# One block per layer in a four-layer gated network on eight cores, with the start and the end of a layer moved inside it and new orders of its units

## The chip, the cores and the metric

The kernel runs on the 8 cores of one Trainium2 chip. There are four sequences; two cores share each sequence, and every core computes layers 0 to 2 for all 512 tokens of its sequence and layer 3 for its own 256. Everything is fp32, except for masks in bf16. No core waits for another. The metric is the time on the device, in us, of the slowest core; the kernel before took 1152.32 us (median of 3 runs: 1148.28, 1152.32, 1240.24).

## The reference

The width is 128. Each layer normalises x, runs a sequence mixer s and a gate g on the result, and adds their product to x:

```
xn = layernorm(x)
s  = attention_or_mamba(xn)      # per layer
g  = silu(ffn(xn))
x  = x + s * g
```

- Layer 0 (L0): attention with 16 heads of 64, one key head, its own layernorm of xn with a gain (called xg in the kernel) ahead of the query projection, unit-length queries and keys; a mixture of 8 experts plus a shared one, top 2 by sigmoid, gelu.
- Layer 1 (L1): causal attention with 16 heads of 64 and biases; a mixture of 8 plus 1 experts, silu(a)*b.
- Layer 2 (L2): s is gelu(xn + output of two Mamba halves, one per direction of time); its gate is a small network of six sub-layers, each with local attention and a gelu-gated ffn.
- Layer 3 (L3): attention with narrow heads, and a mixture of 8 experts with gelu, for the core's own 256 tokens.

## The kernel before, in words

A program is a chain of blocks. A block gives each engine (PE, DVE, ACT, POOL, SP) its list of instructions, ordered among the engines by semaphores only. At the end of the scope around a block the semaphores are cleared and all engines meet in a barrier (`scope`, L36 and L37), so nothing of the next block starts before the last instruction of this one has ended, on any engine, DMA issues too.

`run_stages` (L2913) runs `load_stage` (L82), then for each layer `norm_stage` (L106: statistics on DVE, a power on POOL, xn on DVE, four transposes on PE, one copy xnT on ACT), the layer, and `finish_stage` (L2862: s times gate, then x plus that, on DVE; for L3 also the store of the result). L2 consists of two blocks, `l2_ffn_stage` (L1462) and `mamba_output_stage` (L1412: loads the Mamba gates zs, multiplies them with the sums of the scans, multiplies with Wout, adds xn, gelu). That makes 14 blocks. The barriers stand between all of them.

Within a layer there is a prologue (loads of all weights on SP, in the order written; the router's product `logits`, L446; the projections) and then units: each engine has a function `slot(m)` that names its operations with offsets, such as `scores(m + 8)`, and a loop over m. What is not due in a slot emits nothing. The order of each engine is thus that table of offsets; all waits between engines are explicit. A unit of attention runs scores (PE) -> maxima (DVE) -> exps (ACT) -> inverse_sums (DVE) -> scale (POOL) -> turn (PE) -> copy_turned (DVE and ACT) -> pv (PE) -> collect (ACT), and an expert hidden (PE) -> activation (ACT) -> outputs (PE) -> add_up (DVE). `Attention` starts at L154, `Mixture` at L368; its `finish` (L666) takes one silu over the whole gate once the last expert is added. L0 has 32 units of 16 queries, L1 32 units, L2 24 tiles (6 sub-layers of 4) with 32 Mamba scans beside them, L3 16.

L0's prologue on PE is: `logits`, transposes of xg, key and value products, eight query products (L855) two tiles at a time, each followed by sums of squares (ACT and DVE), a power on POOL (L825) and the normalised queries (L987). L1's is: `logits`, then 16 query and key products (L1186), one value product (L1193) behind every second of them. In L3 the keys go through DRAM: L2630 stores them (k_turn), L2633 reads them back in 16 pieces, both on SP behind the loads of the experts.

## Time and profile before

| | |
|---|---|
| time, median of 3 runs | 1152.32 us (1148.28 to 1240.24) |
| time of the profiled execution | 1146.27 us |
| its span, slowest core (core 4) | 1144.5 us (cores 1136.0 to 1144.5) |
| PE busy | 962.7 us, 84% |
| DVE busy | 745.9 us, 65% |
| ACT busy | 700.7 us, 61% |
| POOL busy | 362.7 us, 32% |
| DMA | 71.77 MB, mean 63 GB/s |
| table loads of ACT | 110, 1283 ns each |

Times are us from the start of the span. An instruction's row gives its start, its duration, engine and line, output<-input with the shapes, a count where several were put together, and in brackets how long its engine was idle before it and what ended that. PEclk is the clock that TensorE was granted, as a share of full speed. "<-PEq L37" behind an idle time means that a barrier ended it. L2's 24 tiles lie from about 400 to 999 us, L0's units from 51 to 210, L1's from 257 to 375, L3's from 1047 to 1140.

### The profile page before, as it was taken

What the parts mean: (1) busy time and instruction counts of PE and PEld (TensorE: products, weight loads), DVE (VectorE), ACT (ScalarE), POOL (GpSimd) and SP (SyncE); (2) the same over time, 40 slices, a digit from 0 to 9 for tenths busy, and PEclk for the clock granted to TensorE, in tenths of its full rate; (3) what the DMA queues carried; (4) which work ended last, traced back from release to release, by engine and by line L of the source; (5) the groups of instructions that cost most, each with busy time, mean ns of one, the idle gap of its engine ahead of it and who ended that gap; (6) DMA issues with size and microseconds to landing.
All of it is one profiled execution on the core that took longest, in us unless ns stands there. A gap on an engine that the chain in (4) does not pass through costs nothing. (4 is left out here: it accounts for less than half of the span.)

```text
span 1144.5 us, 22835 instructions; the slowest of 8 cores (1136.0 to 1144.5 us)
## 1 busy us (share of the span) xinstructions
PE 962.7 (84%) x8091; PEld 671.0 (59%) x8091; DVE 745.9 (65%) x1566; ACT 700.7 (61%) x1939; POOL 362.7 (32%) x345
## 2 busy tenths in 40 slices
PE   3789998489999388999999999999999998635997
PEld 2356676235666135676666666666666666533666
DVE  2644554224555568888898888988889895323453
ACT  1456665237776255687767777777777775302674
POOL 1611322102333024544544453454354333110000
PEclk9999999688999678999999999999999998655898
DMA  4300000320000344443553463463464311033000
GB/s 113 110 1 2 1 1 2 86 72 1 1 1 1 96 135 88 107 109 67 100 128 56 101 127 58 98 139 54 71 148 88 55 39 29 1 106 110 1 1 5
DMA packets 36632, 71.77 MB, mean 63 GB/s; under 512 B 11152, under 2 KB 16552, under 8 KB 36520
## 3 DMA queue, kind: packets, MB, share of 16 engines
q1 hardware_dynamic: 36520, 70.31, 27.1%
q8 instruction: 66, 1.08, 0.4%
q14 instruction: 46, 0.38, 0.1%
HBM read 51.16 MB, written 1.05 MB: 46 GB/s over the span
## 5 line engine op out<-in xcount | busy, mean ns | idle before, releaser
L2454 ACT ACTIVATE l2f_p<-ps,l2f_negmax 128x96 f32<-128x96 f32 x384 | 125.4, 338 | 58.9 <-DVE l2f_negmax L2212 58.7
L1914 PE MATMUL ps<-l2f_wqkv,l2f_xsT 128*128 128x512 f32 x288 | 143.3, 621 | 1.0 <-DMA l2f_b<-L_ffn_b_dram 1.0
L64 ACT ACT_TABLE_LOAD x110 | 141.1, 1283 | 3.9 <-PEq L37 2.0
L274 POOL TENSOR_TENSOR l_p<-l_p,l_rinv 128x256 f32<-128x256 f32 (+18 forms) x64 | 74.7, 1168 | 210.6 <-DVE l_rinv L268 210.6
L1757 POOL TENSOR_TENSOR l2f_cosd<-l2f_cosd,l2f_rn 128x1024 f32<-128x1024 f32 x48 | 91.3, 1902 | 137.0 <-DVE l2f_cosd L2205 130.1
L261 ACT ACTIVATE l_p<-ps,l_negmax 128x128 f32<-128x128 f32 (+27 forms) x160 | 79.3, 501 | 56.8 <-DVE l_negmax L245 55.7
L1801 POOL TENSOR_TENSOR l2f_p<-l2f_p,l2f_rinv 128x384 f32<-128x384 f32 x96 | 80.7, 841 | 76.4 <-DVE l2f_rinv L2220 76.4
L1951 PE MATMUL ps<-l2f_kT,l2f_qT 64*64 64x96 f32 x1536 | 86.2, 253 | 0.0
L1951 PEld LDWEIGHTS ps<-l2f_kT,l2f_qT 64*64 64x64 f32 x1536 | 67.7, 135 | 22.2 <-issue 22.2
L2454 ACT ACTIVATION_READ_ACCUMULATOR l2f_p<-ps,l2f_negmax 128x1 f32 x384 | 77.8, 203 | 0.0
L245 DVE TENSOR_REDUCE l_negmax<-ps 128x2 f32<-128x256 f32 (+22 forms) x80 | 60.9, 761 | 24.9 <-PE ps L231 19.3
L1914 PEld LDWEIGHTS ps<-l2f_wqkv,l2f_xsT 128*128 128x128 f32 x288 | 50.2, 194 | 44.3 <-issue 37.2
L1986 PEld LDWEIGHTS ps<-l2f_pT,l2f_vw 96*64 96x64 f32 x1536 | 53.7, 140 | 32.3 <-issue 18.2
L1986 PE MATMUL ps<-l2f_pT,l2f_vw 96*64 96x64 f32 x1536 | 67.1, 231 | 4.1 <-DVE l2f_pT L2229 3.8
L1409 POOL TENSOR_TENSOR mamba_ysum<-mamba_ysum,mamba_dBx 128x512 f32<-128x512 f32 x32 | 43.1, 1348 | 85.8 <-issue 68.2
L2212 DVE TENSOR_REDUCE l2f_negmax<-ps 128x4 f32<-128x384 f32 x96 | 52.8, 550 | 26.7 <-PE ps L1951 26.7
L2184 DVE TENSOR_TENSOR l2f_cosd<-ps,l2f_rot 128x1024 f32<-128x1024 f32 x48 | 57.8, 1203 | 13.7 <-ACT l2f_sq L2408 13.5
L2229 DVE COPY l2f_pT<-ps 96x512 f32<-96x512 f32 x96 | 65.0, 677 | 0.0
L301 PEld LDWEIGHTS ps<-ident,l_p 128*128 128x128 f32 x406 | 48.4, 146 | 27.4 <-issue 20.9
L312 ACT COPY l_pT<-ps 128x128 f32<-128x128 f32 (+3 forms) x80 | 34.6, 433 | 48.4 <-PE ps L301 47.9
L301 PE MATMUL ps<-ident,l_p 128*128 128x128 f32 x406 | 63.6, 282 | 0.6 <-POOL l_p L274 0.6
L592 PE MATMUL ps<-l_w,l_h 128*128 128x128 f32 x416 | 54.0, 290 | 9.4 <-ACT l_h L581 4.3
(266 smaller groups left out, 2156.1 us busy)
## 6 DMA issues: line engine op xcount, KB each, us to landing
mamba_rows<-mamba_low_rank SPq DMA_DIRECT2D x64, 256.0 KB, 7.0
l2f_wqkv<-L_ffn_Wqkv_dram SPq DMA_DIRECT2D x18, 512.0 KB, 10.4
l2f_vw<-l2f_vt SPq DMA_DIRECT2D x24, 384.0 KB, 4.2
l_w<-L_w_dram SPq DMA_DIRECT2D x10, 768.0 KB, 11.3
l2f_vw<-l2f_vt SPq DMA_DIRECT2D x24, 256.0 KB, 3.6
l2f_wo<-L_ffn_Wo_dram SPq DMA_DIRECT2D x6, 512.0 KB
l2f_vw<-l2f_vt SPq DMA_DIRECT2D x18, 128.0 KB, 2.3
l2f_w<-L_ffn_W_dram SPq DMA_DIRECT2D x6, 344.0 KB
```

Source lines behind the costliest of these rows:

```text
L64: self.nc.scalar.preload_act_table_set(name)
L245: self.nc.vector.tensor_reduce(self.negmax[:, n], self.score_banks(n), AX_X, ALU.max, negate=True).then_inc(self.negmax_ready, 1)
L261: ins = self.nc.scalar.activation(self.p[:, n % self.bufs, h, 0:nk], s[:, h], ACT.Exp, bias=self.negmax[:, n, h:h + 1], accum_out=self.row ...
L274: self.nc.gpsimd.tensor_tensor(self.p[:, n % self.bufs, :, 0:nk], self.p[:, n % self.bufs, :, 0:nk], self.rinv[:, n].unsqueeze(2).broadcas ...
L301: ins = self.nc.tensor.transpose(self.g.ps[:, self.TURN_BANK + h, c * P:(c + 1) * P], self.p[:, n % self.bufs, h, c * P:(c + 1) * P], self ...
L1757: nc.gpsimd.tensor_tensor(heads, heads, rn[:, k].unsqueeze(2).broadcast_to([P, HEADS, DH]), ALU.mult).then_inc(rotated[k], 1)
L1801: nc.gpsimd.tensor_tensor(p[:, i % 2], p[:, i % 2], rinv[:, s, cols].unsqueeze(2).broadcast_to([P, QUAD, KW]), ALU.mult).then_inc(scaled, 1)
L1914: ins = nc.tensor.matmul(g.ps[:, 2 * (k % 2) + hf], xsT[:, WINDOW + t * P:WINDOW + (t + 1) * P], wqkv[:, d % SLOTS, k * HD + hf * 512:k * ...
L1951: ins = nc.tensor.matmul(out[rows, c * KW:(c + 1) * KW], qT[rows, pair, t % 2, j * QB:(j + 1) * QB], kT[rows, pair, w * QB:w * QB + KW], s ...
L1986: ins = nc.tensor.matmul(g.ps[hf * DH:(hf + 1) * DH, 6, c * QB:(c + 1) * QB], vw[:, (QBS * t + j) % (2 * QBS), col:col + DH], pT[:, i % 2, ...
L2229: nc.vector.tensor_copy(pT[:, i % 2].rearrange("p c q -> p (c q)"), g.ps[0:KW, 5]).then_inc(pT_copied, 1)
L2454: ins = nc.scalar.activation(p[:, i % 2, c], g.ps[:, 4, c * KW:(c + 1) * KW], ACT.Exp, bias=negmax[:, s, col:col + 1], accum_out=rowsum[:, ...
```

## The change

Each layer is one block. A new class `Begin` is called first by every engine within the layer's block: for L0 it loads x and the constants, for the others DVE starts with s*gate and the addition to x; then follows the norm as it was, on all engines. `load_stage`, `norm_stage`, `finish_stage` and `mamba_output_stage` are gone; 4 blocks are left. SP issues the layer's loads as soon as the block begins. The Mamba output goes into L2's slots of the last tile (`o_gate`, `o_product`, `o_residual`, `o_gelu`), with zs loaded into weights' space that is free by then. L3's finish and store lie in L3's block, by token tile, and its silu on ACT stands behind the last exps instead of behind all slots. `Mixture.finish` takes one silu per token tile (4, in L3 2). In L0 DVE computes the attention's own row xg ahead of the router (`mix.begin_route`), and `mix.logits` and `router_activation` follow it; the attention's weights load ahead of the router's. In L1 the value products start behind the first eight projections. All `slot` tables of L0 to L3 have new orders and offsets.

The core of the diff:

```diff
+class Begin:
+        if self.k == 0:
             dve.memset(g.neghalf[:], -0.5)
-            dve.wait_ge(landed, 48)
+            dve.wait_ge(self.x_loaded, 16)
+        else:
+            nc.vector.tensor_tensor(g.s[:], g.s[:], g.gate[:], ALU.mult).then_inc(self.prod_done, 1)
+            dve.wait_ge(self.prod_done, 1)
+            nc.vector.tensor_tensor(g.x[:], g.x[:], g.s[:], ALU.add).then_inc(self.x_ready, 1)
...
-        act.wait_ge(self.added, self.E * self.tiles)
-        gate = self.acc[:, 0:self.tiles]
-        self.nc.scalar.activation(gate, gate, ACT.Silu)
+        for t in range(self.tiles):
+            act.wait_ge(self.added, (self.E - 1) * self.tiles + t + 1)
+            self.nc.scalar.activation(self.acc[:, t], self.acc[:, t], ACT.Silu).then_inc(self.final, 1)
...
         def _(pe):
-            mix.logits(pe)
+            begin.tensor(pe)
...
             ins.then_inc(xg_turned, 1)
+            mix.logits(pe)
...
-                if i % 2 == 1:
+                if i >= 2 * PAIRS - 2 * TILES:
 
                     pe.wait_ge(v_loaded, 64)
-                    t, half = i // 4, i // 2 % 2
-                    if i // 2 - 1 > 0:
-                        pe.wait_ge(v_copied, i // 2 - 1)
+                    j = i - (2 * PAIRS - 2 * TILES)
+                    t, half = j // 2, j % 2
+                    if j - 1 > 0:
+                        pe.wait_ge(v_copied, j - 1)
...
+                if m == M - 2:
+                    sp.wait_ge(y_ready, (DEPTH - 1) * TILES)
+                    sp.dma_start(o_zs, mb.gates).then_inc(o_zs_loaded, 16)
...
-    for k, layer in enumerate(LAYERS):
-        norm_stage(g, f"n{k}")
+    for layer in LAYERS:
         layer(g)
-        finish_stage(g, k)
```

How rows move is shown at three places. The first is the start of the program on PE, up to the transposes of the first normalised queries. ps is PSUM, ident the identity of a transpose, l_w the experts, l_qn normalised queries, l_kd the keys and l_rw the router's weights per token. Before:

```order
L446 MATMUL ps<-l_wg,xnT 128x8 x4
L835 MATMUL ps<-ident,l_xg 128x128 x4
L841 MATMUL ps<-l_wkv,l_xb 128x128
L844 MATMUL ps<-l_null_kv,ident 128x128
L841 MATMUL ps<-l_wkv,l_xb 128x128 x4
L855 MATMUL ps<-l_wq,l_xgT 128x512 x4
L862 MATMUL ps<-ident,l_kd 128x128 x5
L855 MATMUL ps<-l_wq,l_xgT 128x512 x2
L877 MATMUL ps<-ident,l_qn 128x128 x8
L855 MATMUL ps<-l_wq,l_xgT 128x512 x2
L520 MATMUL ps<-ident,l_rw 9x128 x4
L877 MATMUL ps<-ident,l_qn 128x128 x16
```

and of the change:

```order
L143 MATMUL ps<-ident,xn 128x128 x4
L848 MATMUL ps<-ident,l_xg 128x128 x4
L453 MATMUL ps<-l_wg,xnT 128x8 x4
L855 MATMUL ps<-l_wkv,l_xb 128x128
L858 MATMUL ps<-l_null_kv,ident 128x128
L855 MATMUL ps<-l_wkv,l_xb 128x128 x4
L869 MATMUL ps<-l_wq,l_xgT 128x512 x6
L876 MATMUL ps<-ident,l_kd 128x128 x5
L869 MATMUL ps<-l_wq,l_xgT 128x512 x2
L891 MATMUL ps<-ident,l_qn 128x128 x8
L527 MATMUL ps<-ident,l_rw 9x128 x4
L891 MATMUL ps<-ident,l_qn 128x128 x16
```

The logits (l_wg) stand behind the transposes of l_xg, six query products (l_wq) ahead of the keys' transposes instead of four, and the block entry between the transposes of xn and the rest is gone. On DVE, in the same place, from the sums of squares (l_ss) on; l_top to l_rw are the router's choice. Before:

```order
L972 TENSOR_REDUCE l_ss<-l_sq 128x8 x2
L976 TENSOR_SCALAR l_ss<-l_ss 128x16
L996 TENSOR_TENSOR l_kd<-l_kraw,l_rn 128x5x64 x2
L972 TENSOR_REDUCE l_ss<-l_sq 128x8 x2
L976 TENSOR_SCALAR l_ss<-l_ss 128x16
L987 TENSOR_TENSOR l_qn<-ps,l_rn 128x512 x2
L490 MAX l_top<-l_pr 128x8 x4
L493 MAX_INDEX l_idx<-l_top,l_pr 128x8 x4
L495 CAST l_idxf<-l_idx 128x32
L505 TENSOR_TENSOR l_pick<-l_iota,l_idxf 128x32 x2
L509 TENSOR_TENSOR l_pick<-l_pick,l_top 128x32 x2
L512 TENSOR_TENSOR l_rw<-l_pick 128x4x8
```

and of the change:

```order
L987 TENSOR_REDUCE l_ss<-l_sq 128x8 x2
L991 TENSOR_SCALAR l_ss<-l_ss 128x16
L497 MAX l_top<-l_pr 128x8 x4
L500 MAX_INDEX l_idx<-l_top,l_pr 128x8 x4
L502 CAST l_idxf<-l_idx 128x32
L512 TENSOR_TENSOR l_pick<-l_iota,l_idxf 128x32 x2
L516 TENSOR_TENSOR l_pick<-l_pick,l_top 128x32 x2
L519 TENSOR_TENSOR l_rw<-l_pick 128x4x8
L987 TENSOR_REDUCE l_ss<-l_sq 128x8 x2
L991 TENSOR_SCALAR l_ss<-l_ss 128x16
L1002 TENSOR_TENSOR l_qn<-ps,l_rn 128x512 x2
L1011 TENSOR_TENSOR l_kd<-l_kraw,l_rn 128x5x64 x2
```

The router's choice moved between the first and the second pair of sums of squares, and the keys (l_kd) behind the first normalised queries.

The second place is PE in L1 from the router's product on, with l_wq, l_wk and l_wv the query, key and value weights. Before:

```order
L446 MATMUL ps<-l_wg,xnT 128x8 x4
L1186 MATMUL ps<-xnT,l_wq 128x512
L1186 MATMUL ps<-xnT,l_wk 128x512
L1193 MATMUL ps<-l_wv,xnT 128x512
L1186 MATMUL ps<-xnT,l_wq 128x512
L1186 MATMUL ps<-xnT,l_wk 128x512
L1193 MATMUL ps<-l_wv,xnT 128x512
L1186 MATMUL ps<-xnT,l_wq 128x512
L1186 MATMUL ps<-xnT,l_wk 128x512
L1193 MATMUL ps<-l_wv,xnT 128x512
```

and of the change:

```order
L453 MATMUL ps<-l_wg,xnT 128x8 x4
L1209 MATMUL ps<-xnT,l_wq 128x512
L1209 MATMUL ps<-xnT,l_wk 128x512
L1209 MATMUL ps<-xnT,l_wq 128x512
L1209 MATMUL ps<-xnT,l_wk 128x512
L1209 MATMUL ps<-xnT,l_wq 128x512
L1209 MATMUL ps<-xnT,l_wk 128x512
L1209 MATMUL ps<-xnT,l_wq 128x512
L1209 MATMUL ps<-xnT,l_wk 128x512
L1209 MATMUL ps<-xnT,l_wq 128x512
L1217 MATMUL ps<-l_wv,xnT 128x512
L1209 MATMUL ps<-xnT,l_wk 128x512
```

The first value product was the third product and is now the tenth. The third place is PE at the end of L2 and the start of L3: l2f_w are the ffn's weights, l2f_xn its input, mamba_wout the Mamba output's weights. Before:

```order
L2025 MATMUL ps<-l2f_xnT,l2f_w 128x128 x2
L2025 MATMUL ps<-l2f_xnT,l2f_w 85x128
L2045 MATMUL ps<-l2f_w,l2f_hid 128x128 x3
L1481 UNCONDITIONAL_BRANCH
L1442 UNCONDITIONAL_BRANCH
L1448 MATMUL ps<-mamba_wout,l2o_y 128x64 x8
L1415 UNCONDITIONAL_BRANCH
L141 UNCONDITIONAL_BRANCH
L145 MATMUL ps<-ident,xn 128x128 x4
L109 UNCONDITIONAL_BRANCH
L2640 UNCONDITIONAL_BRANCH
L2643 MATMUL ps<-xnT,l_wqkv 128x512
```

and of the change:

```order
L2011 MATMUL ps<-l2f_ym,l2f_step_down 128x64
L2041 MATMUL ps<-mamba_wout,l2f_wqkv 128x64 x8
L2018 MATMUL ps<-ident,l2f_xn 128x128
L2022 MATMUL ps<-l2f_xnT,l2f_w 128x128 x2
L2022 MATMUL ps<-l2f_xnT,l2f_w 85x128
L2022 MATMUL ps<-l2f_xnT,l2f_w 128x128 x2
L2022 MATMUL ps<-l2f_xnT,l2f_w 85x128
L2055 MATMUL ps<-l2f_w,l2f_hid 128x128 x3
L1460 UNCONDITIONAL_BRANCH
L2689 UNCONDITIONAL_BRANCH
L143 MATMUL ps<-ident,xn 128x128 x4
L2693 MATMUL ps<-xnT,l_wqkv 128x512
```

The eight products with mamba_wout stand ahead of the last tile's ffn, behind the last shift (l2f_step_down), and of the six branches at ends and entries of blocks two are left.

## Rows read from the trace of the kernel before

**Rows 1.** The page: busy time and share of each engine, and instructions

```profile
PE 962.7 (84%) x8091; PEld 671.0 (59%) x8091; DVE 745.9 (65%) x1566; ACT 700.7 (61%) x1939; POOL 362.7 (32%) x345
```

**Rows 2.** Windows: us, busy PE, PEld, DVE, ACT, POOL, granted clock, DMA share, GB/s

```profile
52.00:80.00 28.00, 22.41 (x157) 14.80 (x156) 11.81 (x38) 16.47 (x47) 3.78 (x8) 1.00 0.00 1
...
500.00:900.00 400.00, 375.04 (x3780) 269.66 (x3775) 357.72 (x644) 299.44 (x941) 181.93 (x185) 1.00 0.47 92
```

**Rows 3.** Timeline of core 4, start to L0's first exponentials (start, us, engine, ...)

```profile
6.36 0.87 DVE L125 BATCH_NORM_STATS2 n_stats<-x 128x6 f32<-128x128 f32 x4 [0.70 <-PEq L37]
...
8.85 1.12 DVE L133 TENSOR_SCALAR xn<-x,n_mv,n_rstd 128x128 f32<-128x128 f32 x4 [1.14 <-POOL n_rstd L139]
...
11.85 0.87 DVE L938 BATCH_NORM_STATS2 l_stats<-xn 128x6 f32<-128x128 f32 x4 [1.88 <-PEq L37]
...
20.75 1.11 DVE L949 TENSOR_SCALAR l_xg<-xn,l_mv,l_rstd 128x128 f32<-128x128 f32 x4
...
25.97 4.89 PE L855 MATMUL ps<-l_wq,l_xgT 128*128 128x512 f32 x8
...
30.79 5.94 POOL L825 TENSOR_TENSOR l_rn<-l_ss,neghalf 128x16 f32<-128x16 f32 x2 [1.31 <-DVE l_ss L976]
...
46.41 4.37 POOL L826 MEMSET l_p<- 128x5120 f32 x1
...
51.45 0.32 ACT L261 ACTIVATE l_p<-ps,l_negmax 128x66 f32<-128x66 f32 x1 [1.04 <-DVE l_negmax L245]
```

**Rows 4.** Timeline, the end of L0 to the last value product of L1

```profile
207.93 0.63 ACT L671 ACTIVATE gate<-gate 128x512 f32<-128x512 f32 x1 [3.79 <-DVE gate L604]
209.68 0.69 DVE L2875 TENSOR_TENSOR s<-s,gate 128x512 f32<-128x512 f32 x1 [1.78 <-PEq L37]
...
217.25 0.33 SPq L426 DMA_DIRECT2D l_wg<-L_wg_dram  x1
...
232.45 2.08 PE L1193 MATMUL ps<-l_wv,xnT 128*128 128x512 f32 x2 [3.73 <-DMA l_wo<-L_attn_Wo_dram]
...
252.72 1.02 PE L1193 MATMUL ps<-l_wv,xnT 128*128 128x512 f32 x2
```

**Rows 5.** Timeline, the start of L2 on SP and PE

```profile
382.86 0.33 SPq L1679 DMA_DIRECT2D l2f_wo<-L_m_Win_dram  x1
...
401.43 0.50 PEld L1914 LDWEIGHTS ps<-l2f_wqkv,l2f_xsT 128*128 128x128 f32 x2 [1.12 <-DMA l2f_wqkv<-L_ffn_Wqkv_dram]
...
424.02 0.50 PE L1945 MATMUL ps<-l2f_band,identb 128*128 128x384 bf16 x1
```

**Rows 6.** Timeline, the Mamba output to the first scores of L3

```profile
1004.77 3.68 PE L1448 MATMUL ps<-mamba_wout,l2o_y 128*128 128x64 f32 x16 [6.36 <-DVE l2o_y L1437]
...
1018.51 0.34 SPq L2619 DMA_DIRECT2D l_wqkv<-L_attn_qkv_weights_dram  x1
...
1026.82 0.33 SPq L2630 DMA_DIRECT2D k_turn<-l_kF  x1
...
1040.43 5.53 SPq L2633 DMA_DIRECT2D l_kT<-k_turn  x16
...
1047.41 0.69 PE L231 MATMUL ps<-l_kT,l_qz 32*128 32x64 f32 x4 [6.53 <-DMA l_kT<-k_turn]
```

**Rows 7.** Timeline, the end of L3

```profile
1137.97 0.20 ACT L2606 COPY s<-ps 32x64 f32<-32x64 f32 x1 [3.00 <-PE ps L2601]
...
1141.83 0.41 SPq L2883 DMA_DIRECT2D out<-s  x1
```

**Rows 8.** POOL groups by form: busy us, mean ns, idle; two memsets

```profile
L1174 POOL MEMSET l_p<- 128x4096 f32 x1 | 3.5, 3512 | 3.0 <-POOLq L37 3.0
L2638 POOL MEMSET l_p<- 128x3072 f32 x1 | 2.7, 2657 | 3.3 <-POOLq L37 3.3
```

**Rows 9.** One line of L2 on DVE: duration ns min/median/max, first and last start

```profile
L2174 DVE TENSOR_SCALAR l2f_ss<-l2f_ss x48: 174/578/1459, 409.4 to 945.0; 128x16 f32<-128x16 f32 x48
```

**Rows 10.** Groups of DVE by form: the scans of Mamba in L2

```profile
L1394 DVE TENSOR_TENSOR_SCAN mamba_hs<-mamba_dA,mamba_dBx 128x512 f32<-128x512 f32 x32 | 43.0, 1345 | 0.0
```

## What the change should do to the time

> **What bounds the kernel now.** I read the page first: PE is busy for 84% of the span, DVE for 65%, ACT for 61% [rows 1]. That is a mean over stages that differ, so the table of windows came next. Over the middle of L2 PE is busy for 375.0 of 400 us at a granted clock of 1.00 and DVE for 357.7 [rows 2]: what the seams do cannot touch this stretch, and an order can win at most the 6% that PE is idle. L0 between 52 and 80 us is looser, 22.4 of 28 us [rows 2]. Then I read the timeline at each seam, where PE is mostly idle, to see which wait ends last there.
>
> At the start, the second layernorm waits for a block entry [rows 3], its result xg is taken at 20.75, and the query products start at 25.97. Each pair of query tiles then needs a power on POOL of 2.97 us (two in 5.94). Four of them run from 30.79 to 46.4, so POOL is idle for 15.6 - 4 x 2.95 = 3.8 us among them, and the first exponentials start at 51.45 [rows 3]. At the end of L0 the gate's silu ends at 208.56, DVE goes on at 209.68, L1's loads are issued from 217.25 on, and PE gets the values' weights 15.2 us later, after an idle 3.73 us [rows 4]. L2's first q/k product stands 18.6 us behind its block's first load and is released by its weights, and the scores 22.6 us behind that [rows 5]. L3's scores stand 28.9 us behind the first load: the store of the keys is issued at 8.3 us, its read-back at 21.9, and PE waits for it for 6.53 us [rows 6]. From the last copy of L3 to the store's issue it is 3.86 us [rows 7].
>
> The sum is made against the profiled execution's own time, 1146.3 us, 1.8 over its span. The runs shown have their median at 1152.3 and their lowest at 1148.3, 2 to 6 us above it, so I add 3 us at the end.
>
> **The change, part by part.**
>
> *L0's start, -10.* The statistics wait for x alone and for no barrier: 4.5 instead of 6.36, an estimate, since x is the first of three loads (-1.9). DVE's idle 1.88 us ahead of the second layernorm goes too, and 0.45 us of casts stand there instead, so its statistics start at about 8.6 instead of 11.85 [rows 3]. xg no longer stands behind the router's product and the scales' load. From the statistics to xn it was 2.5 us [rows 3]; with 2.7 for the same chain xg starts at about 11.3 instead of 20.75, the transposes, logits (1.9) and key products follow, and the queries start at about 17.9 instead of 25.97, -8.1. With six products ahead of the keys' transposes and the router's choice in the cover of a power, POOL's idle 3.8 us falls to about 1.3, the shortest gap of the trace, -2.5. Together -10.6, taken as -10. If the loads land later than that, 3 us come back: -12 to -7.
>
> *L0's units, -3.* DVE takes maxima(n+1) ahead of inverse_sums(n); before, the later unit's maxima sat behind a wait for this unit's exponentials. PE's idle 5.6 of 28 us [rows 2] is what this can win at the start, later stretches have less; the tables also change distances that may cost. Bounds -7 and +3, nearer to the gain.
>
> *L0 to L1, -12.* Barriers, entries and the norm's place are gone: the loads are issued when the silu has ended and one barrier (1.1 us, 208.56 to 209.68 [rows 4]) is over, at 209.7 instead of 217.25, -7.5. What lay before the loads, the finish and the norm, now lies beside them. It is 217.25 - 209.68 = 7.6 us less three entries of about 0.7, so xnT is ready 5.7 us after the block starts, where l_b used to land at +3.7; logits follow, and the first projection starts at +8 instead of +7.7. Of the 24 projections eight come before the first value product, some 7 us of PE's work, so the values' weights (+15.2) are there and the 3.73 us go. The last product then ends at 240 to 242 instead of 253.7, -12; bounds -13 and -9.
>
> *L1's units, +2.* Exponentials, transposes and pv stand one or two slots further apart, both hidden products of an expert adjacent, and the silu six instead of four units behind. PE was near full here, so little can be won, and each of 9 experts may wait up to 1 us: -1 to +9, and +2 as the nearer value.
>
> *L1 to L2, -9.* The loads move forward by 7.4 as in L1, and the first product stays 18.6 us behind them, since it waits for weights [rows 5]. The Mamba prologue is spread differently over the slots; I give it 1.6 of the 22.6 us up to the scores. Bounds -11 and -6.
>
> *L2's tiles, 0.* The steady order is almost the same. The two scans now follow each other, 1.35 us each [rows 10], ahead of a maxima; the powers of Mamba stand elsewhere. Bounds -10 and +10.
>
> *L2 to L3, -16.* L2's last ffn product ended at 998.4, 6.36 us ahead of 1004.77, and L3's block started 20.1 us later [rows 6]. Gone are the Mamba output's block, with its load of zs and its 3.68 us of products, the finish, the norm and four entries. What is left behind 998.4 is an addition and the silu (1.0), one barrier (1.1 as at L0's end) and what the output's work costs within the last tile: its 16 matmuls take 3.68 us at the lower clock, of which I put 2.0 into PE's wait for the last tile's statistics and leave 1.7, plus 0.2 for gelu on ACT. That makes 1002.4 instead of 1018.5, -16.1; the cost within the tile may be 0 to 3. The keys' product then waits for xnT instead of own_tokens, 1.4 us later than before relative to the block, but the store's landing at +21.9 is, I take it, set by the experts' loads queued ahead of it (issued up to +7.6), and doesn't move. If it is a fixed time behind its issue instead, the term is -14.7.
> The Trainium skill ("DMA: Bandwidth & Descriptors", Queues, rings and completion order) says that SP owns one row of rings, whose descriptors each DMA engine consumes in order; by it the store's landing hangs on the bytes ahead, the -16.1; a free-standing store would make it -14.7. The 13.6 us between the two issues [rows 6] agree with the former and don't prove it.
>
> *L3's units, -3.* Six hidden products instead of three run ahead of the scores, within the idle 6.53 us, at about 1.2 us each: 3.6 us of PE's work at the lower clock leave the path. Bounds -6 and +1.
>
> *The end, -2.* Silu runs beside the last unit, two tile stores overlap, and a barrier is gone, of 3.86 us [rows 7]. Bounds -3 and -1.
>
> Sum: -10 - 3 - 12 + 2 - 9 + 0 - 16 - 3 - 2 = -53. 1146.3 - 53 + 3 = 1096 us.
>
> **The rivals.**
>
> *A lock between POOL and DVE, 1102.* In the new blocks POOL's memset of l_p (3.51 us in L1, 2.66 in L3 [rows 8]) follows the norm's power at once, beside DVE's four xn instructions. In the trace of before xn takes 1.11 us with POOL idle [rows 3]. For it: a small tensor_scalar of L2 varies from 174 to 1459 ns [rows 9], so something holds it up at times. Were xn held until the memset ends, the path would grow by 3.5 + 2.7, about 6 us. Against it: nothing here shows which neighbour did it.
> The Trainium skill ("SBUF — State Buffer", Who interferes with whom) has it that tensor_scalar in a two-port mode and a GpSimd instruction exclude each other for the whole instruction; by that rule this rival's 1102 is the time.
>
> *The loads bound the seams, 1111.* If DMA landings move with less than the issue (each seam's weights compete with the norm for nothing, but L3's read-back, L0's scales and L1's output weights stay later), L0 keeps 5 of its 10, L1 gives back its 3.7, L2 and L3 3 each: +15.
>
> *The orders lose, 1120.* If the new tables cost 1 us per tile of L2, 24 us come back. PE has 6% idle there, 1.4 us per tile, so this means that a chain through maxima, exponentials and scale sets the tile.
> *The other side:* DVE's two scans (2 x 1.35 us [rows 10]) put maxima(m - 1, 0) off, ACT's exponentials and PE follow in every tile, and nothing takes it up: at 3.5 us per tile +84, 1180. It decides from 53 / 24 = 2.2 us per tile on. Against it: only 16 tiles have scans, and DVE has a tenth of its time free.
>
> *The orders win, 1072.* Half the PE idle of L2 (some 18 us) and of L0 (6) goes.
>
> *The change does little, 1139.* If each seam is bound by a chain that the barriers only covered, what goes is ten boundaries of blocks at 0.7 to 1.3 us, some 10 us.
>
> **How the numbers follow.** Chances: forecast 0.60 (its own range 1084 to 1108), the lock 0.10, the loads 0.08, the orders win 0.07, the orders lose 0.09, little 0.04, slower 0.02. The range 1076 to 1121 holds the first three and most of the next two. 2% of 1152 is 23 us, about what a measurement of this kernel tells from no change: under 1129 lie the first four and 0.08 of "the orders lose", 0.93; within 2% its rest and "little", 0.05; slower, 0.02.
>
> **What would show it.** L0's query products at about 18 us and exponentials near 41. L1's first load within 1.5 us of L0's last silu, no idle over 1 us ahead of the first value product. The scores of L2 about 40 us behind its block's first load. L3's first load 3 to 4 us behind L2's last ffn product, its read-back's issue 22 us behind that. xn at 1.1 us beside the memset (at 3 to 4 the lock holds). Windows of L2's middle with PE at 93 to 95%; 1 us more or less per tile makes the forecast wrong by 24. It would also be wrong if the seams' gaps stay as long as before with other names on the releasers.

## The result, and the profile after

The changed kernel takes 0.951 of the time before (95% interval 0.937 to 0.964). In some runs the cores of one die show a lower granted clock and the time is some per cent longer; the ratios leave such runs out, so of the changed kernel's four 1086.9 and 1099.0 us count, 1106.9 and 1197.9 don't. On 1150.3 us, the median before, that is 1094 us; the forecast was 1096. The profiled execution took 1099.0 us with a span of 1097.2 on core 5, but the eight cores now lie apart, 1073.0 to 1097.2, where before they lay at 1136.0 to 1144.5.

From the page of the changed kernel, the row that answers to [rows 1]:

```profile
span 1097.2 us, 22615 instructions; the slowest of 8 cores (1073.0 to 1097.2 us)
PE 972.0 (89%) x8091; PEld 685.1 (62%) x8091; DVE 748.9 (68%) x1568; ACT 698.2 (64%) x1944; POOL 365.2 (33%) x345
```

PE has the same 8091 matmuls and is 9 us busier on this core than before, so the gain is idle time, and part of the busy time is a lower clock (below).

The timeline of core 5 at the start, for [rows 3]:

```profile
3.71 0.87 DVE L121 BATCH_NORM_STATS2 l_n_stats<-x 128x6 f32<-128x128 f32 x4 [2.78 <-DMA x<-x_tokens]
...
10.20 1.11 DVE L961 TENSOR_SCALAR l_xg<-xn,l_mv,l_rstd 128x128 f32<-128x128 f32 x4 [1.13 <-POOL l_rstd L834]
...
17.20 4.19 PE L869 MATMUL ps<-l_wq,l_xgT 128*128 128x512 f32 x8
...
24.88 2.90 POOL L838 TENSOR_TENSOR l_rn<-l_ss,neghalf 128x16 f32<-128x16 f32 x1 [0.68 <-DVE l_ss L991]
25.45 3.54 PE L869 MATMUL ps<-l_wq,l_xgT 128*128 128x512 f32 x4 [4.07 <-DVE l_qn L1002]
...
30.63 2.90 POOL L838 TENSOR_TENSOR l_rn<-l_ss,neghalf 128x16 f32<-128x16 f32 x1 [2.85 <-DVE l_ss L991]
...
34.83 2.90 POOL L838 TENSOR_TENSOR l_rn<-l_ss,neghalf 128x16 f32<-128x16 f32 x1 [1.30 <-DVE l_ss L991]
...
42.13 0.32 ACT L267 ACTIVATE l_p<-ps,l_negmax 128x66 f32<-128x66 f32 x1 [0.24 <-POOL l_p L839]
```

The query products start at 17.2 instead of 26.0, but the gaps between the powers on POOL did not shrink: the third pair of query products (25.45) waits 4.07 us until DVE has read the first pair out of its PSUM banks, which DVE can only do behind the first power, so the third power starts 2.85 us behind the end of the second.

The same core from L0's last silu to L1's first projection, for [rows 4]:

```profile
191.51 1.08 ACT L678 ACTIVATE gate<-gate 128x128 f32<-128x128 f32 x4 [3.01 <-DVE gate L611]
193.76 0.33 SPq L433 DMA_DIRECT2D l_wg<-L_wg_dram  x1
...
197.65 3.51 POOL L1196 MEMSET l_p<- 128x4096 f32 x1
197.73 4.08 DVE L129 TENSOR_SCALAR xn<-x,l_n_mv,l_n_rstd 128x128 f32<-128x128 f32 x4 [1.12 <-POOL l_n_rstd L149]
...
204.81 2.05 PE L1209 MATMUL ps<-xnT,l_wq 128*128 128x512 f32 x2
```

SP issues the loads 1.17 us behind the silu (191.51 + 1.08 to 193.76). But the four xn take 4.08 us instead of 1.11, from POOL's clearing of l_p on. And from the Mamba output to L3's scores, for [rows 6] (the store and its read-back are k_turn and l_kT):

```profile
966.87 1.65 PE L2055 MATMUL ps<-l2f_w,l2f_hid 128*128 128x128 f32 x6 [0.96 <-DVE l2f_hid L2279]
968.55 0.29 DVE L2304 TENSOR_TENSOR gate<-ps,l2f_ymb 128x128 f32<-128x128 f32 x1 [1.74 <-PE ps L2055]
968.88 0.63 ACT L2575 ACTIVATE gate<-gate 128x512 f32<-128x512 f32 x1 [3.37 <-DVE gate L2304]
970.92 0.35 SPq L2656 DMA_DIRECT2D l_wqkv<-L_attn_qkv_weights_dram  x1
...
974.91 3.22 DVE L129 TENSOR_SCALAR xn<-x,l_n_mv,l_n_rstd 128x128 f32<-128x128 f32 x4 [1.14 <-POOL l_n_rstd L149]
...
982.31 0.33 SPq L2673 DMA_DIRECT2D k_turn<-l_kF  x1
992.65 8.04 SPq L2676 DMA_DIRECT2D l_kT<-k_turn  x16
...
1002.27 0.69 PE L237 MATMUL ps<-l_kT,l_qz 32*128 32x64 f32 x4 [0.96 <-DMA l_kT<-k_turn]
```

L3's first load is issued 4.05 us behind the start of the row of L2's last ffn product, where it was 21.8 us on the core shown ahead. The store of the keys is issued 3 us later than before relative to the block (11.4 against 8.3 us), and yet the read-back comes at 21.7 against 21.9: that agrees with the loads issued ahead as the cause, and keys_first below shows it. Between the last copy (1092.98) and the out store (1093.94) 0.96 us are left of the 3.86 in [rows 7].

With the start of the same instructions read from the timelines of all eight cores, this is where the time went. Each number is the median over the cores of one stretch in us, from the start of one row to the start of the next, and the second column is the first experiment below, the new blocks with all old orders. A median hides where cores go two ways, in L2 and in L3; the text below says where.

| stretch | before | new blocks, old orders | changed |
|---|---|---|---|
| start to L0's query products | 26.6 | 17.3 | 17.3 |
| to L0's first exponentials | 25.5 | 25.5 | 25.3 |
| to L1's first load | 166.0 | 158.4 | 151.6 |
| to L1's first projection | 9.6 | 11.1 | 11.1 |
| to the last value product | 27.2 | 25.3 | 22.7 |
| L1's first scores to L2's first load | 125.5 | 117.9 | 113.0 |
| to L2's first q/k product | 18.7 | 21.3 | 19.5 |
| to L2's first scores | 22.6 | 22.8 | 20.3 |
| to L2's last ffn product | 567.0 | 574.1 | 572.0 |
| to L3's first load | 21.6 | 4.1 | 4.1 |
| L3's first load to its first scores | 29.4 | 29.6 | 30.2 |
| L3's scores to the store of out | 89.9 | 92.1 | 86.4 |

### The profile page after: what moved, and what is told of

It reads as the page before. It is cut to its first block and busy times, and to the rows that moved or that the text cites. A ratio compares the mean times of both kernels' runs of the same rounds, so it can differ in the third digit from the quotient of the medians.

```text
span 1097.2 us, 22615 instructions; the slowest of 8 cores (1073.0 to 1097.2 us)
## 1 busy us (share of the span) xinstructions
PE 972.0 (89%) x8091; PEld 685.1 (62%) x8091; DVE 748.9 (68%) x1568; ACT 698.2 (64%) x1944; POOL 365.2 (33%) x345
## 3 DMA queue, kind: packets, MB, share of 16 engines
q8 instruction: 66, 1.08, 0.4%
## 5 line engine op out<-in xcount | busy, mean ns | idle before, releaser
L2485 ACT ACTIVATE l2f_p<-ps,l2f_negmax 128x96 f32<-128x96 f32 x384 | 125.5, 340 | 51.9 <-DVE l2f_negmax L2224 51.5
L1911 PE MATMUL ps<-l2f_wqkv,l2f_xsT 128*128 128x512 f32 x288 | 150.3, 647 | 1.1 <-ACT l2f_xsT L2432 0.8
L1948 PE MATMUL ps<-l2f_kT,l2f_qT 64*64 64x96 f32 x1536 | 90.4, 261 | 0.0
L1948 PEld LDWEIGHTS ps<-l2f_kT,l2f_qT 64*64 64x64 f32 x1536 | 71.4, 141 | 25.7 <-issue 25.7
L1911 PEld LDWEIGHTS ps<-l2f_wqkv,l2f_xsT 128*128 128x128 f32 x288 | 51.7, 200 | 45.7 <-issue 41.4
L307 PE MATMUL ps<-ident,l_p 128*128 128x128 f32 x406 | 68.1, 289 | 0.0
L1961 PE MATMUL ps<-ident,l2f_p 128*96 128x128 f32 x384 | 63.4, 291 | 4.0 <-POOL l2f_p L1797 4.0
L307 PEld LDWEIGHTS ps<-ident,l_p 128*128 128x128 f32 x406 | 47.6, 146 | 21.1 <-issue 18.9
L2217 DVE TENSOR_TENSOR l2f_cosd<-l2f_cosd,l2f_swp 128x1024 f32<-128x1024 f32 x48 | 59.1, 1230 | 2.5
```

What stands on the lines that cost most here:

```text
L307: ins = self.nc.tensor.transpose(self.g.ps[:, self.TURN_BANK + h, c * P:(c + 1) * P], self.p[:, n % self.bufs, h, c * P:(c + 1) * P], self ...
L1911: ins = nc.tensor.matmul(g.ps[:, 2 * (k % 2) + hf], xsT[:, WINDOW + t * P:WINDOW + (t + 1) * P], wqkv[:, d % SLOTS, k * HD + hf * 512:k * ...
L1948: ins = nc.tensor.matmul(out[rows, c * KW:(c + 1) * KW], qT[rows, pair, t % 2, j * QB:(j + 1) * QB], kT[rows, pair, w * QB:w * QB + KW], s ...
L1961: ins = nc.tensor.transpose(g.ps[0:KW, 5, c * P:(c + 1) * P], p[:, i % 2, c], g.ident[:])
L2485: ins = nc.scalar.activation(p[:, i % 2, c], g.ps[:, 4, c * KW:(c + 1) * KW], ACT.Exp, bias=negmax[:, s, col:col + 1], accum_out=rowsum[:, ...
```

## The experiments

**Old orders in the new blocks.** All thirteen slot tables of before, and L1's value products where they were:

```diff
-                if i >= 2 * PAIRS - 2 * TILES:
+                if i % 2 == 1:
-                    j = i - (2 * PAIRS - 2 * TILES)
+                    j = i // 2
-                turn_weights(m + 7)
-                outputs(m + 2)
-                pv(m)
...
+                turn(m - 6, 0)
+                turn(m - 6, 1)
+                turn_weights(m + 1)
...
```

> The changed kernel with the slot tables of the kernel before in all four layers and the value products of L1 behind every second projection: blocks, start, finish and the Mamba output as in the change. If the seams bring what the forecast gave them (10 + 12 + 9 + 16 + 2, less 4 for the value products and 2 for L0's powers), the time is 43 us under before, about 1104 to 1108, and the stretches between the first scores and the last output of each layer are as long as before. If the orders bring a good part (L0 7 us and L1 5 us, as the changed trace says, and L2 costs 5), the stretch L0 is 7 us and L1 5 us longer than in the changed kernel and L2's 5 us shorter. If the changed tiles of L2 are longer for another reason, the beginning of the block or the clock, L2's stretch stays at 572 us on the median core.

Measured: ratio 0.968 (0.966 to 0.970), 1112.3 us, and the middle column of the table. So the blocks brought 3.2% (37 us) and the orders 1.7% (0.968 less 0.951, 20 us), the latter with an uncertainty as wide as the change's interval. The stretches are sharper: L0's is 6.8 us longer with the old tables on the median core, L1's 4.8.

**Old orders in L2 alone.** The four tables of L2:

```diff
-                project(m, 2)
-                m_project(m + 1, 1)
-                m_low_rank(m, 1)
...
+                mix(m - 3)
+                scores(m - 2, 2)
+                m_low_rank(m - 1, 0)
...
```

> The changed kernel with the slot tables of before in L2 alone (the Mamba output's parts beside the last tile's ffn as in the change). From the first scores to the last ffn product L2 takes 572.0 us on the median core in the changed kernel and 567.0 before. If the new tables cost this, 567 plus what the output's products cost, 568 to 570. If the output's work in the last tile is the cost, it stays near 572. By the forecast, which gave the tables nothing, within 2 us of the changed kernel.

Measured: ratio 0.951 (0.946 to 0.957), as the changed kernel. With L2's old tables the q/k product comes at 21.1 and the scores 23.0 us later (19.5 and 20.3 with the new), and then the stretch to the last ffn product is 568.5 instead of 572.0. Between the 8th and the 16th tile, on cores at full clock, eight tiles take 184.9 us by the old tables and 183.7 by the new ones in every trace (first matmul of the shift to that of the shift eight tiles on). So the new tables win 0.15 us per tile and about 4 us at the start, of which 2 to 3 are used up before the first shift (38.2 us from the scores, 35.5 with the old tables). The rest of what makes the stretch longer lies in the last tiles and goes with the granted clock, not with the tables. From the 16th shift to the 24th and from there to the last ffn product it took 176.2 and 8.8 us on core 7 of the changed kernel, at a clock of 0.98 between 925 and 945 us, and 180.0 and 10.5 on core 0, at 0.84. With L2's old tables it was 176.0 and 8.8 on the core at 1.00 and 181.3 and 10.5 on three at 0.83; in the kernel before, 176.0 to 181.3 and 8.9 to 9.3. The output's products, 1.95 us at 958.51 on core 5, stand in that last piece, and at the higher clock they cost nothing there: 8.8 us with them, 8.9 before without them.

**Clearing behind the normalisation.**

```diff
             begin.gpsimd(pool)
+            pool.wait_ge(begin.xn_ready, NT)
             nc.gpsimd.memset(at.p[:], 0.0).then_inc(at.p_zeroed, 1)
```

> The changed kernel, but POOL waits in L1 and L3 until the four xn are written before it clears l_p. In the changed kernel the first of L1's four xn takes 3.50 us and ends with the clearing of 3.51 us, and L1's first projection starts 11.05 us behind the block's first load. If the two hold each other off (the lock), the four xn take 1.1 us again in both layers, L1's first projection starts at about 8 to 8.5 us, and L3's store of the keys is issued at about 9.2 us instead of 11.4. L1's scores then come 3 us earlier. In L3 nothing more is won if the experts' loads ahead of it set when the store lands (read-back still issued at 21.7), 2.2 us if the store takes a fixed time. Time: -3 to -5 us against the changed kernel. If the long xn has another cause, such as the loads that land at the same time, it stays at 3.5 us and the time is the same.

The timeline of its core 0, at L1's start:

```profile
198.22 1.12 DVE L129 TENSOR_SCALAR xn<-x,l_n_mv,l_n_rstd 128x128 f32<-128x128 f32 x4 [1.12 <-POOL l_n_rstd L149]
...
199.39 3.51 POOL L1197 MEMSET l_p<- 128x4096 f32 x1 [1.21 <-DVE xn L129]
...
203.10 2.08 PE L1210 MATMUL ps<-xnT,l_wq 128*128 128x512 f32 x2 [0.69 <-DMA l_bk<-L_attn_bk_dram]
```

The xn take 1.12 us again: the two did hold each other off. The single instructions of the changed kernel, from the trace's view of line 129 on core 5, say the same:

```profile
L129 DVE TENSOR_SCALAR xn<-x,l_n_mv,l_n_rstd x12: 328/379/3503, 6.2 to 977.8; 128x128 f32<-128x128 f32 x12
```

One of them lasted 3.50 us against a median of 0.38. In L0 the two don't hold each other off in the same way: a shorter clearing on POOL (L832, 0.63 us from 6.11) starts just ahead of the four xn at 6.20, and they take 1.19 us; why isn't shown. Of the 3.0 us this gives back in L1, 1.5 are won (first projection at 9.5 us on the median core instead of 11.05), since now the bias l_bk is the last to arrive. In L3 the store goes out at 9.2 instead of 11.4 and the scores come 1.9 us earlier, but L3 as a whole is not shorter in this trace: from the scores to the store of out it took 91.7 us on five cores, 88.1 and 89.0 on two and 82.3 on one (how L3 differs between cores is in the last section). The time is not settled by this kernel's own runs (1087.8, 1088.6, 1137.9, 1177.7 us).

**Where the store of the keys stands among the loads.** One group of three experts ahead of the store, one behind it, one behind the read-back:

```diff
+            mix.load_experts(sp, "L3", 0, 1)
             sp.wait_ge(kF_ready, 1)
             sp.dma_start(kd, kF[:]).then_inc(kd_stored, 16)
+            mix.load_experts(sp, "L3", 1, 2)
             sp.wait_ge(kd_stored, 16)
...
+            mix.load_experts(sp, "L3", 2)
```

> The changed kernel, but in L3 SP issues only the first group of three experts ahead of the keys' store, the second behind it and the third behind the read-back. In the changed kernel the store is issued 11.4 us behind the block's first load, the read-back at 21.7, and the scores start at 30 to 31. If the bytes of the loads ahead hold the store up, it lands within about 4 us, the read-back is issued at about 15 to 17 and the scores start at 23 to 26: 5 to 8 us less, of which some is lost again if the hidden products then wait for their weights. If the store takes a fixed time of about 10 us, nothing moves.

SP's queue on core 1 of this kernel:

```profile
962.43 0.35 SPq L2656 DMA_DIRECT2D l_wqkv<-L_attn_qkv_weights_dram  x1
...
973.83 0.33 SPq L2673 DMA_DIRECT2D k_turn<-l_kF  x1
974.20 0.43 SPq L445 DMA_DIRECT2D l_w<-L_w_dram  x1
974.67 0.45 SPq L446 DMA_DIRECT2D l_w<-L_w_dram  x1
975.99 7.76 SPq L2677 DMA_DIRECT2D l_kT<-k_turn  x16
```

The store is done in 2.15 us instead of 9.9: the loads queued ahead of it held it up. The read-back then took up the time won, and the scores still start 30.1 us behind the first load. The ratio is 0.946 (0.944 to 0.949), 1087.6 us, not to be told from the change. The next two kernels tell why. Both remaining groups behind the read-back:

> The changed kernel, but in L3 only the first group of experts is loaded ahead of the keys' store, and the other two groups behind the read-back. With one group between store and read-back the store landed in 2.2 us instead of 9.9, but the read-back then took 16.6 us instead of 9.4. If the bytes ahead in SP's queue are all there is to it, store and read-back now take 2.2 and 3 to 5 us and the keys are there 17 to 19 us behind the block's first load. PE still has six hidden products in front of the scores, which end at 30, so the scores start at 29 to 30.5 and the time is the same within 1 us. If the read-back with its 16 small pieces is slow by itself, it stays above 9 us.

Store 2.05 us, scores at 30.2 us: the same with no load at all in between, and PE waits for nothing ahead of them, so its six hidden products in front of the scores set their start, as expected. Then the experts one slot later, on three engines:

```diff
-                hidden(m + 4, 1)
+                hidden(m + 3, 1)
-                outputs(m + 3)
+                outputs(m + 2)
-                hidden(m + 5, 0)
+                hidden(m + 4, 0)
```

> As keys_ahead, and the experts of L3 one slot later on PE, DVE and ACT, so that four hidden products lie in front of the first scores instead of six. If those products are the next wait, the scores start at 26 to 27 us behind the block's first load instead of 30.4, and 3 us are won, unless the later experts lose them at the end (gelu and outputs one slot later: up to +2). Against the kernel before: 3 us less than the changed kernel, if the clock of L3's first 20 us is as before.

The scores start at 26.7 us on the median core, as expected, and from the scores to the store it is 87.5 us on all eight cores. L3 as a whole takes 114.0 to 114.9 us, where in the changed kernel it took 112.5 to 112.8 on four cores and 120.5 to 123.0 on the other four. So beside that trace it wins 6 to 8 us on one half and loses 1.5 to 2 on the other. Ratio 0.949 (0.940 to 0.958), not to be told from the change.

**Three parts undone at once**, in three layers: the router ahead of xg in L0 (loads, product, choice), the value products of L1 where they were, and L3's silu behind all slots.

```diff
+            mix.logits(pe)
             pe.wait_ge(xg_ready, TILES)
...
-                if i >= 2 * PAIRS - 2 * TILES:
+                if i % 2 == 1:
...
-                finish(m - 11)
...
+            mix.finish(act)
```

> The changed kernel with three parts undone, each in a stretch of its own. L0: the router's loads, product and choice ahead of xg again, tables as in the change. The router's last load then is issued 2.5 us later than the attention's and xg waits behind z: query products at about 20 to 21 us instead of 17.3, +3, all of it still there at the first exponentials. If the loads set the start anyway, 17.3 stays. L1: value products behind every second projection: first projection to last value product 25 to 27 us instead of 22.7 (values' weights late by 2 to 4 us). If the start at +11 has given the weights time, 22 to 23 us. L3: the silu behind all slots of ACT: 1.3 to 1.7 us more from the last units to the store, or nothing if the last copy was waited for anyway.

L0's start on core 5 of this kernel:

```profile
8.97 1.87 PE L453 MATMUL ps<-l_wg,xnT 128*128 128x8 f32 x8 [0.67 <-ACT xnT L156]
...
12.04 1.10 DVE L964 TENSOR_SCALAR l_xg<-xn,l_mv,l_rstd 128x128 f32<-128x128 f32 x4
...
17.26 3.52 PE L869 MATMUL ps<-l_wq,l_xgT 128*128 128x512 f32 x4
```

xg comes 1.8 us later than with the change (12.04 against 10.20), and the query products start at 17.26 against 17.20: the router's product, 1.87 us, now runs while PE would wait for xg, where in the change it stands behind it. The first exponentials start as early too, 42.6 us on the median core against 42.8. So the order of the two is worth nothing. The value products behind every second projection cost 1.6 us on the median core (24.4 instead of 22.7), and this too is two cases: nothing on four cores (22.1 to 22.5), 4 to 5 us on the others (26.3 to 28.1), where the wait of before is back, here on core 1:

```profile
212.86 2.07 PE L1217 MATMUL ps<-l_wv,xnT 128*128 128x512 f32 x2 [3.51 <-DMA l_wo<-L_attn_Wo_dram]
```

The late silu costs 1.6 (84.1 and 92.1 us from scores to store on the two kinds of cores, against 82.6 and 90.3).

**Two causes by name.** In L0 DVE's inverse_sums ahead of maxima again; in L1 ACT's old table alone.

```diff
+                inverse_sums(m + 5)
                 maxima(m + 6)
...
-                inverse_sums(m + 5)
...
-                collect(m - 19)
-                exps(m - 14)
-                silu(m - 20)
-                copy_second(m - 17)
+                exps(m - 15)
+                silu(m - 19)
+                collect(m - 18)
+                copy_second(m - 16)
```

> The changed kernel with two orders undone, each in a stretch of its own. L0: DVE takes inverse_sums ahead of maxima again, which is what the forecast named as the cause of the gain there. From the first exponentials to L1's first load it is 151.6 us in the changed kernel and 158.4 with all old tables. If that one place is the cause, about 158; if the tables' other distances are, 151 to 153. L1: ACT's old table alone (exponentials one slot, copies and silu one unit earlier in the row). From the scores to L2's first load it is 113.0 us in the changed kernel and 117.9 with all old tables. If ACT's order brings the gain, 117 to 118; if the distances of PE and DVE do, 113 to 114.5.

L0's stretch is 151.8 us: DVE's order of these two is not the cause. L1's is 198.0, 85 us longer than with the new table and 80 longer than with all old ones. What PE waited for there on core 3, by the view of the waits (us in all, times, longest):

```profile
PE ps L232 <- ACT l_p L267: 54.3, 28, 3.8
PE ps L307 <- DVE l_pT L318: 3.8, 2, 1.9
```

In nearly every unit (28 of 32) the scores wait for exponentials of which they need the bank: ACT's table can't be set back without PE's. Which distance brings L1's gain this run doesn't say.

**One operation of L0 on PE.** hidden ahead of the turns instead of behind them:

```diff
                 pv(m)
+                hidden(m + 5)
                 turn(m + 1, 0)
...
-                hidden(m + 5)
                 bias_product(m + 3)
```

> The changed kernel with one operation of L0's PE table moved: hidden stands ahead of the two transposes of the probabilities instead of behind them, so that only the next scores lie between a unit's transposes and its product with the values, as in the kernel before; DVE and ACT as in the change. With all old tables PE waits for the copies of the turned probabilities 3.2 us in seven waits and for ACT's gelu 3.8 us, and L0's units take 158.4 us instead of 151.6. If the distance from the transposes to the product is the cause, those waits come back and the stretch takes 154 to 158 us. If the lead over the gelu is, it stays at 151.6 to 152.5.

The stretch takes 159.2 us (one trace; 159.2 on seven cores, 159.9 on one): this one place is worth all of L0's gain of 6.8, and more. But not for the wait named. The first waits of PE in L0's units on core 3, before, with the change, and with hidden ahead:

```profile
PE ps L592 <- ACT l_h L581: 4.3, 5, 1.2
PE ps L331 <- DVE l_pT L312: 3.2, 7, 0.7
PE ps L557 <- DVE gate L604: 1.6, 4, 0.7
```

```profile
PE ps L599 <- ACT l_h L588: 2.8, 3, 1.2
PE ps L599 <- DVE l_h L577: 1.7, 4, 0.9
PE ps L564 <- DVE gate L611: 1.3, 2, 0.7
```

```profile
PE ps L564 <- DVE gate L611: 5.0, 8, 1.0
PE ps L599 <- ACT l_h L588: 2.1, 3, 0.9
```

The product with the values (L331, now L337) waited for DVE's copy of the turned probabilities seven times; with the change it doesn't, since hidden (two matmuls of 512 columns, about 1 us) stands between. With hidden ahead that wait does not come back to the top of the list either; instead hidden itself waits for the bank that DVE's addition to the gate still reads, eight times. All of PE's waits in the stretch add up to 8.2 us with the change and to 14.4 with hidden ahead, so they hold 6.2 of the 7.6 us. I read it so that the place works from both sides: it gives DVE time to add, and then DVE time to copy. That reading is argued from the lists; no run changes one side alone.

**The best version found, twice.** keys_ahead4 and the late clearing together:

> As keys_ahead4, and POOL clears l_p in L1 and L3 only behind the four xn. L1's scores 2 us earlier as in late_zero, L3's store of the keys at 9.2 us instead of 11.4 and its scores at 24.5 instead of 26.5: 4 us less than keys_ahead4 and 5 to 7 less than the changed kernel, about 1086. If L3's prologue is bound by the products between them, only L1's 2 us.

Scores of L3 at 23.9 us, L1's start 1.8 us earlier, and the cores span 1062.9 to 1075.4 us.

Then once more, on one chip with the changed kernel:

> The same kernel as combo, for its interval beside the changed kernel. By the medians over the cores of the stretches it is 2.0 us shorter in L1's start and 7.2 in L3 than the changed kernel, 9 us in all, of which the cores that had L3's higher clock anyway win 3 and 2: ratio to before about 0.940 against 0.950, undisturbed runs near 1078.

> The changed kernel itself on the same chip as combo_again: undisturbed runs at 1085 to 1090 us, the others up to 1110 by cores whose clock stays at 0.81 into L2; its stretches as in the first trace within 0.1 us where the clock is full (151.6, 113.0 and 183.7 us for eight tiles of L2).

The combination: ratio 0.943 (0.939 to 0.947), median 1082.8 us; the changed kernel: 0.946 (0.943 to 0.950), median 1089.1. By these intervals the two can't be told apart. By stretches they can: L3 as a whole 109.5 to 112.2 us on all cores against 112.5 to 123.7, and L1's start 1.4 us shorter. Much of that gain doesn't show in the time: L3 is now nearly the same on all cores, and L2 sets which core is slowest (565.2 to 573.7 us from its scores to its last ffn product in the combination's trace). The changed kernel's second trace agrees with its first within 0.1 us in L0's units (151.6), L1's (113.0) and, on the cores at full clock, L2's eight tiles (183.8).

## Why the prediction was right, and where it wasn't

The total was right: 1096 forecast, 1094 by the ratio. That it came so near is in part luck: L0's and L1's units won 11.6 us where the sum had 1, and L2's tiles (+5.0 for 0), L3 up to its last copy (+0.4 for -3) and the way from L0 to L1 (-10.6 for -12) gave 9.8 back. Term by term:

- **L0's start, -10:** measured -9.3 - 0.2. Right in size. The query products came at 17.3 (forecast 17.9), since x landed at 3.7 and not 4.5; beside the median core of before, 26.6, that is 9.3 earlier and not 8.1. But the -2.5 from POOL's gaps did not come: the term left out that the third pair of products needs the banks of the first. What the sum gave to xg standing ahead of the router was wrong in its cause: undone, it costs nothing.
- **L0's units, -3:** too small, -6.8. The stretch to L1's first load fell by 14.4, of which 7.6 is the seam (the old-orders kernel) and 6.8 the orders. I named the place of maxima on DVE; it is the place of hidden on PE.
- **L0 to L1, -12:** -7.6 for the earlier loads as forecast (-7.5), then +1.5 to the first projection and -4.5 in the projections (2.6 of it from orders and the values' place, by old_orders; 1.6 from the place alone, by parts_undone), together -10.6. The idle time ahead of the value products went as forecast, by their place and by the later start. The step that failed is "xnT is ready 5.7 us after the block starts", and with it the first projection at +8: xnT was ready at 9.3 (203.04 less 193.76), 3.0 of it by the lock between POOL and DVE, and the projection came at +11.05; without the lock it still comes at +9.5, when l_bk lands. The lock was a rival at 0.10 with a price of 3.5 + 2.7. Its mechanism is there; what it costs is 1.5 us at L1's first projection and 1.9 at L3's first scores, since loads come right behind, and of the latter no run shows anything in the time.
The Trainium skill ("SBUF — State Buffer", Who interferes with whom) has tensor_scalar in a two-port mode and a GpSimd instruction exclude each other for the whole instruction. The trace agrees in L1, 3.50 us for an instruction that otherwise takes 0.38, beside a memset of 3.51, and it disagrees in L0, where the memset of 0.63 us that started first did not hold xn up.
- **L1's units, +2:** wrong in sign, -4.8. The step "PE was near full here, so little can be won, and each of 9 experts may wait up to 1 us" read PE as full, and it wasn't: for the same 938 matmuls PE was busy for 112.3 us and idle for 5.8 with the old orders (core 4), and busy for 108.7 and idle for 4.3 with the new ones. So most of the gain lies in what the trace counts as busy time. Which of the distances brings it no run shows.
- **L1 to L2, -9:** -7.6 for the seam (in the stretch above), then -1.5 to the scores: -9.1. The sum is as forecast; its parts aren't, since the first product moved 0.8 us back and the scores 2.3 forward. Inside it the orders won 4 and the new block lost 3.
- **L2's tiles, 0:** eight tiles in the middle 1.2 us shorter, so -0.15 each; the whole stretch +5.0 on the median core, within the bounds. Of it 2.9 come before the first shift, which doesn't follow the earlier scores, and the last tiles add up to 4 on cores at the lower clock.
- **L2 to L3, -16:** -17.6 from the last ffn product to L3's first load. The output's products, for which the sum left 1.7, cost nothing at the higher clock and up to 1.7 at the lower, so -17.6 to -15.9. The read-back is issued 21.2 us behind the first load on the median core (before 21.9), as forecast by the loads ahead in the queue. That was argued; keys_first showed it, 2.15 instead of 9.9 us.
- **L3's units, -3:** the six hidden products run ahead of the scores as the step had it, but they don't fit into the wait: they fill it, and the scores start 0.9 us later behind the first load (30.2 against 29.4). From the scores to the last copy it is 85.5 us on the median core against 86.0, -0.5, and that is a mean of two: -4.4 on four cores and +3.3 or more on the others, by the granted clock at both ends of the layer (last section). How much of the -4.4 the six products give, no run shows. The -3.5 of the table's row holds the next term.
- **The end, -2:** the last copy to the store fell from 3.86 to 0.96, -2.9, of which 1.7 is the silu's place.

The rivals on the other side did not come: two scans in a row cost L2's tiles nothing.

## What to carry to other kernels

A barrier between stages costs more than its own microsecond when loads are issued behind it: here the blocks without seams were worth 7.6 us up to the first load at each of two seams, and the norm then ran beside the loads (at L1 1.5 us of the 7.6 went again by the clearing beside it). Look at what a merged stage brings side by side: an instruction that hid in its own block, such as a clearing on POOL, can hold up DVE on the path, and a small store can stand behind megabytes of loads on its queue. Orders written by hand are one set over all engines; ACT's table alone set back cost 85 us, and one operation on PE out of place 7.6.

## What the runs showed of the hardware

The granted clock makes several times out of one program. Windows of the changed kernel in L2, columns as in [rows 2], first of core 5, then of core 7 in the same execution:

```profile
430.00:480.00 50.00, 49.23 (x435) 35.94 (x433) 38.27 (x73) 34.97 (x109) 21.54 (x24) 0.81 0.34 85
...
450.00:451.00 1.00, 1.00 (x3) 0.45 (x2) 1.00 (x3) 0.46 (x3) 0.56 (x1) 0.81 1.05 378
...
530.00:580.00 50.00, 49.23 (x432) 35.83 (x428) 40.05 (x75) 34.82 (x110) 23.15 (x25) 0.81 0.42 98
```

```profile
430.00:480.00 50.00, 47.80 (x498) 35.37 (x495) 43.18 (x81) 39.88 (x123) 23.45 (x25) 1.00 0.37 100
```

0.81 is neither of the clock's two levels (1.00 is 2.4 GHz, 0.50 is 1.2), and not a mean of stretches at one and at the other either: it stands in every window from 422 to 582 us, down to those of 1 us. Four matmuls of 512 columns (L1911) take 2.39 us in it and 1.98 on core 7. In 50 us core 5 does 432 to 435 matmul records where core 7 does 468 to 498, and from its first shift to the eighth it takes 174.2 us instead of 159.7: 14.5 us, more than any term of the sum but one. It explains the spans of 1094.5 and 1097.2 on cores 4 and 5. It came in five of the thirteen traces with new blocks, on two or four cores, always on both of a pair (0 and 1, 2 and 3, 4 and 5, 6 and 7) while the other pair of the same die could stay at 1.00, and not in the one trace of before. In the 5 us before it, 417 to 422, PE was busy throughout on core 5 as on core 7, at 1.00 and 0.99; what sets it off stays open.

L3 goes two ways as well. Windows from the changed kernel, core 7 and then core 4, from the first scores on:

```profile
987.00:992.00 5.00, 4.13 (x24) 3.75 (x23) 1.33 (x4) 1.98 (x5) 0.00 (x0) 0.65 0.00 0
992.00:997.00 5.00, 3.90 (x23) 2.18 (x24) 2.40 (x8) 2.60 (x4) 0.00 (x0) 1.00 0.00 0
```

```profile
1001.00:1006.00 5.00, 4.13 (x24) 3.83 (x23) 1.32 (x4) 1.98 (x5) 0.00 (x0) 0.65 0.00 0
1006.00:1011.00 5.00, 4.39 (x16) 2.34 (x16) 1.76 (x5) 2.02 (x3) 0.00 (x0) 0.70 0.00 0
1011.00:1016.00 5.00, 4.74 (x27) 4.15 (x26) 1.51 (x6) 1.28 (x5) 0.00 (x0) 0.62 0.00 0
```

Five microseconds of the same 24 matmuls, and then one core goes on at full clock and the other is low for most of the next ten, which puts it 2.5 us back. Through the middle of the layer both keep step at 1.00, and at the end they part again, by another 5 us. Core 4, and then core 7 at the same place behind its scores:

```profile
1071.00:1076.00 5.00, 5.00 (x42) 4.06 (x41) 2.68 (x6) 2.23 (x6) 0.00 (x0) 1.00 0.01 3
1076.00:1081.00 5.00, 4.36 (x23) 3.82 (x22) 1.21 (x4) 2.61 (x7) 0.00 (x0) 0.52 0.00 0
```

```profile
1062.00:1067.00 5.00, 4.08 (x36) 3.78 (x37) 1.20 (x4) 3.70 (x9) 0.00 (x0) 1.00 0.00 0
```

That makes 82.6 and 90.2 us from the scores to the store. In the trace with the experts one slot later all eight cores take the same 87.5.
